# State space kernels of a perceiver layer: the products of four neighbouring channels go to four column groups of TensorE

**Trace summary.** How to read it: one execution, slowest core, us unless ns; L and a number is a source line. 1 busy time by engine, 2 the same in 40 slices (tenths; PEclk the granted TensorE clock), 3 DMA queues, 4 the chain that set the end, 5 groups by cost and what they waited for, 6 DMA issues and landing times. The chain is left out here.

```text
span 3932.7 us, 67821 instructions
## 1 busy us (share of the span) xinstructions
PE 3149.1 (80%) x23916; PEld 1783.0 (45%) x24192; DVE 2416.3 (61%) x3728; ACT 1834.6 (47%) x2471; POOL 258.4 (7%) x140
## 2 busy tenths in 40 slices
PE   0567999999999999999843586766769779889998
PEld 0454656565666666666521233333334334444443
DVE  7936888888888888888537166767733421621222
ACT  5415676767676767777332255555520000500111
POOL 0000000000000000000000214325320000000000
PEclk9968999999999999999966876866889889989999
DMA  3423121222222222222020532423442211048998
GB/s 135 145 91 127 61 92 63 90 65 86 69 83 72 82 73 81 74 76 79 24 99 18 171 115 79 161 81 103 140 163 105 99 35 65 1 169 313 402 401 329
DMA packets 149889, 463.56 MB, mean 118 GB/s; under 512 B 16541, under 2 KB 37533, under 8 KB 148325
## 3 DMA queue, kind: packets, MB, share of 16 engines
q1 hardware_dynamic: 148070, 457.11, 33.1%
q0 software_dynamic: 1664, 4.33, 0.4%
HBM read 421.41 MB, written 20.05 MB: 112 GB/s over the span
## 5 line engine op out<-in xcount | busy, mean ns | idle before, releaser
L705 DVE TENSOR_TENSOR xh_prob_low<-xh_prob 128x1024 bf16<-128x1024 f32 x512 | 625.4, 1225 | 177.1 <-ACT xh_prob L599 177.1
L599 ACT ACTIVATE xh_prob<-xh_ps 128x1024 f32<-128x1024 f32 x512 | 522.2, 1023 | 272.2 <-PE xh_ps L505 261.4
L502 PE MATMUL xh_ps<-xh_v_parts,xh_prob 128*128 (+1 forms) x4096 | 422.1, 220 | 0.3 <-DVE xh_prob_low L705 0.3
L505 PE MATMUL xh_ps<-xh_v_parts,xh_prob_low 128*128 (+1 forms) x4096 | 409.2, 193 | 0.0
L492 PE MATMUL xh_ps<-xh_q_low_max,xh_k_high_one 128*128 128x512 bf16 x1024 | 388.6, 379 | 18.3 <-ACT xh_q_low_max L592 12.0
L502 PEld LDWEIGHTS xh_ps<-xh_v_parts,xh_prob 128*128 128x128 bf16 x4096 | 367.8, 97 | 57.9 <-DVE xh_prob_low L705 0.4
L574 ACT CAST xh_prob<-xh_ps 128x1024 bf16<-128x1024 f32 x384 | 375.8, 1014 | 27.2 <-PE xh_ps L481 22.3
L505 PEld LDWEIGHTS xh_ps<-xh_v_parts,xh_prob_low 128*128 128x128 bf16 x4096 | 362.2, 98 | 57.5
L490 PE MATMUL xh_ps<-xh_q_high,xh_k_parts 128*128 128x512 bf16 x896 | 339.9, 379 | 4.3 <-ACT xh_prob L599 4.3
L444 PE MATMUL xh_ps<-xh_ctx,x_wk 128*128 128x512 bf16 x1033 | 249.8, 386 | 62.7 <-DVE xh_k_parts L651 49.6
L459 PEld LDWEIGHTS xh_ps<-x_wv,xh_ctx 128*128 128x128 bf16 x4608 | 265.9, 100 | 54.1 <-issue 54.1
(11 more groups left out here) (455 smaller groups left out, 4288.1 us busy)
## 6 DMA issues: line engine op xcount, KB each, us to landing
xh_ctx<-ctx_parts SPq DMA_DIRECT2D x132, 768.0 KB, 4.2
tk_ctx<-ctxN SPq DMA_DIRECT2D x80, 768.0 KB, 4.2
moe_wg<-E_rg SPq DMA_DIRECT2D x24, 2048.0 KB, 21.8
moe_wu<-E_ru SPq DMA_DIRECT2D x24, 2048.0 KB, 19.0
moe_wd<-E_rd SPq DMA_DIRECT2D x24, 2048.0 KB, 21.7
tk_keys<-topk_keys SPq DMA_DIRECT2D x132, 132.0 KB
xh_k_high_one<-xh_k_parts SPq DMA_DIRECT2D x256, 64.0 KB, 2.0
ssm_context<-ctxT SPq DMA_DIRECT2D x16, 768.0 KB, 5.5
```

What stands on the lines that cost most here:

```text
L502: pe.matmul(ps[:, b, at:at + 2 * XE + 1], phigh[u][:, h, t * P:(t + 1) * P], vv[:, gt, h, 0:2 * XE + 1], start=(first and at == 0), stop=F ...
L505: ins = pe.matmul(ps[:, b, at + XE:at + 2 * XE + 1], plow[u][:, h, t * P:(t + 1) * P], vv[:, gt, h, XE:2 * XE + 1], start=False, stop=last ...
L599: act.activation(prob[u][:, :, :], ps[:, 2 + 2 * (u % 2):4 + 2 * (u % 2), :], ACT.Exp, scale=XSCALE).then_inc(p_ready, 1)
L705: dve.tensor_tensor(plow[u][:, :, :], prob[u][:, :, :], phigh[u], ALU.subtract).then_inc(p_low, 1)
```

**Timings so far.**

| what | before |
|---|---|
| time, median of 3 runs | 3937.13 us (3932.12 to 3939.36) |
| the profiled execution's own time | 3934.53 us |
| span of its profile | 3932.7 us |
| TensorE busy | 3149.1 us (80%) |
| VectorE busy | 2416.3 us (61%) |
| ScalarE busy | 1834.6 us (47%) |
| mean granted TensorE clock | 0.904 |

**Computes.**

```python
dt = jnp.exp(log_dt)                       # 512 channels
A = A_re + 1j * A_im                       # 512 channels x 64 states
dtA = dt[:, None] * A
dC = C * (jnp.exp(dtA) - 1.0) / A
powers = jnp.exp(dtA[:, :, None] * jnp.arange(L))     # L = 512 steps
K = 2.0 * jnp.einsum('dn,dnl->dl', dC, powers).real
Kf = jnp.fft.rfft(K, n=2 * L, axis=-1)     # the spectrum that the phase "ssm" stores
```

**Change tried.** Channel d of a group now writes its product to the PSUM partitions 32 (d mod 4) to 32 (d mod 4) + 31, where all channels wrote to partitions 0 to 31; the bank and the 16 columns of a channel stay as they were. ScalarE reads each group from four stretches of partitions in PSUM. It does so in sixteen copies of 32 partitions x 64 elements in place of four of 32 x 256. Arithmetic, waits and buffers are the same.

```diff
--- before.py
+++ after.py
@@ -1131,9 +1131,11 @@
 
                 act.wait_ge(k_done, g + 1)
                 u = g % 2
-                for c in range(4):
-                    ins = act.copy(K[SR * c:SR * (c + 1), :, g * DG:(g + 1) * DG],
-                                   ps[0:SR, 2 * u:2 * u + 2, :].rearrange("p b (d i c) -> p c i b d", c=4, i=4)[:, c, :, :, :])
+                dst = K[:, :, g * DG:(g + 1) * DG].rearrange("p i (b q e) -> p e i b q", b=2, e=4)
+                for e in range(4):
+                    got = ps[SR * e:SR * (e + 1), 2 * u:2 * u + 2, :].rearrange("p b (q e i c) -> p e c i b q", e=4, i=4, c=4)
+                    for c in range(4):
+                        ins = act.copy(dst[SR * c:SR * (c + 1), e, :, :, :], got[:, e, c, :, :, :])
                 ins.then_inc(k_out, 1)
 
             def take_spectrum(h):
@@ -1292,8 +1294,8 @@
                         pe.wait_ge(k_out, g - 1)
                     for d in range(DG):
                         e = q * DG + d
-                        ins = pe.matmul(ps[0:SR, 2 * u + d // 32, (d % 32) * SL:(d % 32 + 1) * SL],
-                                        right[h][:, :, e], left[h][:, :, e], start=True, stop=True)
+                        ins = pe.matmul(ps[SR * (d % 4):SR * (d % 4 + 1), 2 * u + d // 32, (d % 32) * SL:(d % 32 + 1) * SL],
+                                        right[h][:, :, e], left[h][:, :, e], start=True, stop=True, skip_group_check=True)
                     ins.then_inc(k_done, 1)
                 pe.wait_ge(k_out, HD // DG * (h + 1))
                 pe.wait_ge(table_loaded, 16)
```

**Outcome.** The kernel needs nearly the same time, 0.15% more.

The changed kernel takes 3944.03 us (median of 22 runs, 3934.57 to 3954.16), beside 3939.1 us of the kernel before in as many runs: ratio 1.0015, 95% interval 1.0008 to 1.0022, so about 5.9 us slower (0.0015 x 3939), or 3.2 to 8.7 us by the interval; the two medians lie 4.9 us apart. The profiled execution itself took 3954.16 us, the longest of the 22, and its span (3952.3 us) is 19.6 us longer than that of the profile before. The changed phase accounts for 6.6 us of these. The rest arises later, in code that did not change: from the spectrum's store on, the profiled executions took 3952.3 - 267.97 = 3684.3 us after and 3932.7 - 261.34 = 3671.4 us before. That part varies between executions: a second profile of the changed kernel has 3945.5 - 266.15 = 3679.4 us there.

What follows compares the result with a forecast made beforehand. The prediction took VectorE to bound the first half of the channels, and TensorE's products plus the last copies the second. It summed 3937.1 + 0 (products) + 1.6 (copies) = 3938.7 us, range 3918 to 3944.

Steps and rivals of the forecast that it cites:

- Another column group brings no gain on TensorE, 0 us: TensorE's products, second half: about 65 ns a record at either clock looks like a fixed instruction or operand-read cost; gain 0 us.
- The longer copies cost 1.6 us: ScalarE's copies after the second half's last group are exposed: sixteen take 3.1 us in place of 1.5 us, +1.6 us.
- Longer copies in the first half hide in ScalarE's gaps, and what counts is the second half: First phase: VectorE paces the first half, ScalarE is busy only 27.98 us there; only the second half is on the path.
- The forecast of the other side, quicker products and 3918 us: Second half: products sharing column groups now overlap, copies set the pace; 35.3 us becomes about 16; over 0.2% faster: 0.27.
- The sum: Whole kernel: 3937.1 us plus 1.6 us for the exposed last copies gives 3938.7 us.

**Why the change made the kernel slower, and where the prediction failed.**

**The main cause.** VectorE sets the pace of the first half of the channels (51.45 of 52 us busy). With neighbouring products in different column groups, TensorE reads operands with a 1 KB step twice as densely, and every SBUF operation that meets them is stretched: a VectorE operation of 1.75 us took 6.76 us, ones of 2.30 and 1.24 us took 5.83 and 5.38. The second half of the channels began 12.9 us later (10.9 us in a second profile). There the quicker products won back 6.0 us (6.8). At the spectrum's store the changed kernel was 6.6 us late (4.8), which agrees with the 5.9 us of the 22 runs. Three runs show it:
- With the same products issued sixteen at a time in one column group, VectorE's hold-ups were gone (1.75 us) and the time was that of before, 3939.35 us, ratio 1.0003.
- With column groups in the second half alone the kernel took 3934.12 us, ratio 0.9989 (0.998 to 0.9999). The whole loss is the first half.
- With operands next to each other the hold-ups were gone too, although the records came every 14.4 ns and not every 30. (That kernel leaves out the selection of the channel, so it shows only what the step does.)

**Another column group brings no gain on TensorE, 0 us: wrong, and the first of two steps that failed.** From the equal pace at a granted clock of 1.00 and of 0.50 (65.3 and 65.8 ns) the prediction concluded that a record has a fixed cost, of the instruction or its operand reads. The observation was right, the conclusion too narrow. A wait of a product for the one before it in the same column group doesn't follow the clock either: with operands next to each other, one column group kept 54.8 ns at clock 1.00 and 53.7 ns at 0.50, while four groups reached 14.4 ns at 0.50. The change took a record from 65.8 to 30 ns.

The Trainium skill, "TensorE: Matmul & The Clock Gate", section "Part 3: Packing small matmuls — row/col tiling", says that matmuls in different tiles of the array run at the same time, and gives 2.38 times for three column tiles with 512 columns. The trace agrees: 65.8 / 30 = 2.2 times for four here, 3.7 times with unit-step operands.

**The longer copies cost 1.6 us: mis-sized, by the slope.** The prediction put a copy of 64 elements at 191 ns, sixteen at 3.1 us; they take 4.4 us, 275 ns each, where nothing disturbs them. It extrapolated from 362 ns for 256 elements on 32 partitions and 590 ns for 512 on 128, two copies of different shape and both longer. Four copies took 1.5 us, so the last group's cost is 2.9 us. It did not show in the time where the products stayed in one column group for sixteen at a time: there they were an unforeseen 3.6 us quicker over the second half, 30.07 in place of 33.70 us, and hid it. In the changed kernel it is part of the 24.95 us of copies that set the second half's pace.

**Longer copies in the first half hide in ScalarE's gaps, and what counts is the second half: the second step that failed.** The copies did hide, but the first half was put at nothing and lost 12.9 us. VectorE's longer operations there add up to 13.1 us, so the copies had no part in it. The prediction looked for the cost of the copies, and not for what a denser TensorE does to VectorE. It named VectorE as the pacemaker, which is why each stretched microsecond counted.

**The forecast of the other side, quicker products and 3918 us: half right.** The overlap came, but the stretch from first product to spectrum took 29.3 us and not 16. The copies set its pace as foreseen, at 6.2 us a group (24.95 us / 4) and not 3.1: 4.4 us of their own, and the rest hold-up, since with unit-step operands 64 of them took 17.67 us. Even so column groups in the second half alone won 6 us by their profile, 4.3 us (0.4 to 7.9) by the ratio. What the forecast lacked was the price in the first half.

The Trainium skill, "TensorEngine Tiling (Array Packing)", section "PSUM Bottleneck", warns that after a fourfold speedup of TensorE the copy out of PSUM may become the limit. The trace agrees for the second half, at 2.2 times: with four copies of 256 elements in place of sixteen of 64, it took 18.3 us in place of 29.3.

**The sum.** The predicted 3938.7 us lie 5 us under the measured 3944.03, which is just above the range's end (3944), and slower was the way forecast. The nearness and the sign are luck: a gain of 6 us and a loss of 13 us were both missed, and the 1.6 us forecast stood for something else. Not settled: why an operation met by the same products took 6.76, 3.75 or 3.40 us in different executions (the granted clock was 1.00, 0.50 and 1.00), and which part of SBUF's access is the bottleneck. Nor did a run separate the higher rate of the reads from the overlap of neighbours in different column groups, as both came together; that the rate does it is argued.

**What to carry to other kernels.**

A pace that the clock leaves alone can still be a wait between neighbours in one column group; spreading small products over column groups breaks it. Before doing so, look at the step of their operands and at who else works in SBUF at that time: if that engine sets the pace, a faster TensorE off the path can cost more than it gives. Put the packing where the products themselves are waited for, give them operands that lie close together, and count the pieces of the copy out.

**What the runs showed of the hardware that was not expected.**

- Records of 32 + 16 float32 columns with a 1 KB step over four column groups, every 25 to 38 ns, stretched VectorE and ScalarE operations in SBUF up to 4.3 times (5.38 for 1.24 us). With the same step in one column group at a time, every 58.7 or 65.8 ns, VectorE was not held up (1.75 us), and ScalarE a little: an activation took 2.08 or 2.09 us in place of 1.91. Without the step, every 14.4 or 53.7 ns, there was no stretch (1.75 and 1.91 us).
- The Trainium skill, "SBUF — State Buffer", section "SBUF: two separate sides", says that among engines only the port pair shared by VectorE and GpSimd causes contention, and that TensorE and ScalarE wait on nobody. The measurement differs, and decides: a cast of ScalarE took 5.09 us in place of 1.56 beside the products, GpSimd being idle. The same page, section "Door 1: The DMA port swizzle", tells of 16-byte lines in SBUF and a penalty for each access that crosses to a new one. That agrees with the vanishing of the hold-ups at unit step, though no run here shows the size of a line.
- Within one column group a record took 53.7 to 54.8 ns at either clock level with unit-step operands, and 65.3 to 65.8 ns with the 1 KB step. The order of channels matters as well: every fourth channel in turn gave 58.7 ns. Why was not tried.
